# Attention values spread over partitions by DMA, and the last GELU unit moved in among the exponents

### What does this kernel compute?

```python
def layer(x):
    xn = layernorm(x)                                   # over 128 features
    return x + attention(xn) + feed_forward(xn)

def attention(x):                                       # 16 heads of 8
    q = x @ wq.T + bq
    qh = q.reshape(16, b, s, 8); kh = vh = qh           # one projection for all three
    p = softmax(qh @ kh.T / sqrt(128))
    return (p @ vh).reshape(b, s, 128) @ wu.T + bu

def feed_forward(x):                                    # ternary weights, one scale a column
    h = silu(x @ w1.T * s1) * (x @ w2.T * s2)           # 128 -> 512
    h = gelu(h @ h1.T * t1); h = gelu(h @ h2.T * t2)    # the exact GELU, 512 -> 512, twice
    return h @ w3.T * s3                                # 512 -> 128
```

### Which lines change?

The values no longer pass through TensorE. ScalarE writes the queries of each tile in another order (`spread_values`, four instructions), and 16 DMAs on the SyncE queue, 32 KB each in runs of 16 floats, bring them to the positions' partitions for all eight subs (`move_values`). The values of the eight subs have one buffer, in the space of `hf`; GpSimd sets the ones beside them. `values`, `values_out`, the pick matrix and `round_pick` are gone. So that values and keys agree, the keys' positions stand in another order, made by two transposes in the place of one.

The last hidden unit gets bank 7 and stands after the scores of group 0. In the place of its GELU, VectorE computes the argument of the tanh form (`late_argument`, four instructions), ScalarE applies Tanh after the fourth exponent (`late_tanh`), and VectorE makes the product and its two parts (`late_parts`). The Exp table is loaded ahead of that. The first down product stands after the scores of group 1, the second one inside the loop, at group 3.

```diff
     up_hi, up_lo, mid_hi, mid_lo = mem["up_hi"], mem["up_lo"], mem["mid_hi"], mem["mid_lo"]
-    q_full, v_aug, probs = mem["q_full"], mem["v_aug"], mem["probs"]
+    q_full, v_flat, probs = mem["q_full"], mem["v_flat"], mem["probs"]
+
+
+    v_aug = hf[:].rearrange("p k t -> p (k t)").rearrange("p (s n f) -> p s n f", s=SUBS, n=P // BLOCK_TOK)
     q_square = mem["o_feat"]
...
     def hidden_bank(n):
-        return bank[:, (4 + n) % 6]
+        return bank[:, 7] if n == 2 * UNITS - 1 else bank[:, (4 + n) % 6]
...
-    def values_area(s):
-        return sub_bank(s)[:, 0:P]
+    def weighted(s, h, c, g):
+        return v_aug[:, s, g * HALVES + h].rearrange("p (v b) -> p b v", b=CHUNKS)[:, c]
...
             def move_turned(s):
-                sp.wait_ge(sem["turned"], 2 * (s + 1))
+                sp.wait_ge(sem["turned"], (CHUNKS + 1) * (s + 1))
                 if s < 2:
...
                     sp.wait_ge(sem["scores_done"], 2 * HALVES * (s - RING + 1))
-                    sp.wait_ge(sem["v_done"], s - RING + 1)
                 sp.dma_start(moved_slots[s % RING].bitcast(F32), turned[:, s % 2]).then_inc(sem[f"moved{s % RING}"], 16)
+
+
+            def move_values(u):
+                sp.wait_ge(sem["v_spread"], CHUNKS * (u + 1))
+                if u == 0:
+                    sp.wait_ge(sem["gated_high_done"], UNITS - 2)
+                    sp.wait_ge(sem["gated_low_done"], UNITS - 2)
+                    sp.wait_ge(sem["gated_low_pool"], 2)
+                for n in range(P // BLOCK_TOK):
+                    sp.dma_start(v_aug[:, u * SUB:(u + 1) * SUB, n, 0:PAIR], v_flat[n * BLOCK_TOK:(n + 1) * BLOCK_TOK, u].rearrange("t m s e -> t (m s) e")
+                                 ).then_inc(sem[f"v_moved{u}"], 16)
...
             load_raw(5)
+            for u in range(TILES):
+                move_values(u)
             for s in range(SUBS):
...
             pool.memset(mem["minus_half"][:], -0.5).then_inc(sem["const_set"], 1)
-            pool.memset(v_aug[:], 1.0).then_inc(sem["ones_set"], 1)
             pool.wait_ge(sem["const_set"], 1)
...
                 for at in range(first, end, HID):
-                    if n == 1 and at == first + 2 * HID:
+                    if n == 1 and at == first + 3 * HID:
                         gated_high(1)
...
                 nc.gpsimd.tensor_tensor(low, hf[:, k], high.bitcast(F32), ALU.subtract).then_inc(sem["gated_low_pool"], 1)
+
+            def set_ones():
+                pool.wait_ge(sem["gated_high_done"], UNITS - 2)
+                pool.wait_ge(sem["gated_low_done"], UNITS - 2)
+                pool.wait_ge(sem["gated_low_pool"], 2)
+                pool.memset(v_aug[:, :, :, PAIR:], 1.0).then_inc(sem["ones_set"], 1)
...
             round_weights(3)
+            set_ones()
             general["gpsimd"](pool)
...
                 high, low = (h[:, k // KB, k % KB] for h in hidden_out[layer])
-                if n == 2 * UNITS - 1:
+                if n == 2 * UNITS - 2:
                     dve.wait_ge(sem["gelu_done"], n + 1)
...
                 nc.vector.tensor_tensor(low, hidden_bank(n), high.bitcast(F32), ALU.subtract).then_inc(sem["low_done"], 1)
+
+
+            def late_argument():
+                half_x, inner = o_tok[:, 0], o_tok[:, 1]
+                at = 4 * KB - 1
+                dve.wait_ge(sem["hidden_done"], 2 * UNITS)
+                nc.vector.tensor_scalar(half_x, hidden_bank(2 * UNITS - 1), scales[:, at:at + 1], 0.5, ALU.mult, ALU.mult).then_inc(sem["late_steps"], 1)
+                dve.wait_ge(sem["late_steps"], 1)
+                nc.vector.tensor_tensor(inner, half_x, half_x, ALU.mult).then_inc(sem["late_steps"], 1)
+                dve.wait_ge(sem["late_steps"], 2)
+                nc.vector.tensor_scalar(inner, inner, 4 * GELU_CUBE, 1.0, ALU.mult, ALU.add).then_inc(sem["late_steps"], 1)
+                dve.wait_ge(sem["late_steps"], 3)
+                nc.vector.tensor_tensor(inner, inner, half_x, ALU.mult).then_inc(sem["late_steps"], 1)
+
+
+            def late_parts():
+                half_x, inner = o_tok[:, 0], o_tok[:, 1]
+                high, low = up_hi[:, TILES - 1, KB - 1], up_lo[:, TILES - 1, KB - 1]
+                dve.wait_ge(sem["late_tanh"], 1)
+                nc.vector.scalar_tensor_tensor(out=inner, in0=inner, scalar=1.0, in1=half_x, op0=ALU.add, op1=ALU.mult).then_inc(sem["late_steps"], 1)
+                dve.wait_ge(sem["late_steps"], 5)
+                nc.vector.tensor_copy(high, inner).then_inc(sem["late_steps"], 1)
+                dve.wait_ge(sem["late_steps"], 6)
+                nc.vector.tensor_tensor(low, inner, high.bitcast(F32), ALU.subtract).then_inc(sem["low_done"], 1)
...
                 dve.wait_ge(sem["peak_spread"], 1)
-                dve.wait_ge(sem["v_done"], 1)
                 nc.vector.tensor_scalar(mem["shift"][:], project_area(0)[:, 0:1], -SCORE_SCALE, None, ALU.mult).then_inc(sem["shift_ready"], 1)
...
                 dve.wait_ge(sem["worst_flipped"], 1)
-                dve.wait_ge(sem["v_done"], 2)
                 dve.wait_ge(sem["peak_done"], 1)
...
                     dve.wait_ge(sem[f"moved{(s - 2) % RING}"], 16 * ((s - 2) // RING + 1))
-                nc.vector.transpose(turned[:, s % 2, 0].rearrange("p (h j t) -> p j h t", h=HALVES, j=NJ),
-                                    src.rearrange("p j c d -> p j (c d)").unsqueeze(2).broadcast_to([P, NJ, 2, 2 * HD])).then_inc(sem["turned"], 1)
+                for c in range(CHUNKS):
+                    nc.vector.transpose(turned[:, s % 2, 0].rearrange("p (h c t m) -> p c m h t", h=HALVES, c=CHUNKS, m=PAIRS)[:, c],
+                                        src.rearrange("p (m b) c d -> p b m (c d)", b=CHUNKS)[:, c].unsqueeze(2).broadcast_to([P, PAIRS, 2, 2 * HD])).then_inc(sem["turned"], 1)
                 nc.vector.transpose(turned[:, s % 2, 1].rearrange("p (h j t) -> p j h t", h=HALVES, j=NJ),
                                     src.unsqueeze(3).broadcast_to([P, NJ, 2, 2, HD])).then_inc(sem["turned"], 1)
-
-
-            def values_out(s):
-                dve.wait_ge(sem["v_done"], s + 1)
-                if s == 0:
-                    dve.wait_ge(sem["ones_set"], 1)
-                if s >= 2:
-                    dve.wait_ge(sem["pv_done"], HALVES * (s - 1))
-                    dve.wait_ge(sem["o_flipped"], s - 1)
-                nc.vector.tensor_copy(v_aug[:, s % 2].rearrange("p h c g v -> p (h c g) v")[:, :, 0:HD],
-                                      values_area(s).rearrange("p (n d) -> p n d", d=HD)).then_inc(sem["v_out"], 1)
...
                 gated_low(k)
-            for n in range(2 * UNITS):
+            for n in range(2 * UNITS - 1):
                 if n == 2:
...
                     peak_score()
+                if n == 12:
+                    turn(2)
                 if n == 13:
                     shift()
-                    values_out(0)
-                if n == 14:
                     raise_flag()
-                    values_out(1)
                 hidden_low(n)
-            turn(2)
+            late_argument()
             add_feed_forward(0)
+            late_parts()
             turn(3)
...
                 if s == SUBS - 3:
-                    features_out(s)
-                values_out(s + 2)
-                if s < SUBS - 3:
-                    features_out(s)
+                    ahead = dve.mark_branch_hint_location()
+                    flag = general["flagged"](dve)
+                features_out(s)
                 if s + RING < SUBS:
...
                 add_attention(s)
-            ahead = dve.mark_branch_hint_location()
-            flag = general["flagged"](dve)
             turn_outputs(SUBS - 2)
...
-            def round_pick():
-                act.wait_ge(sem["small_b_loaded"], 16)
-                nc.scalar.activation(mem["pick"][:], mem["small"][:, PICK:PICK + QUADS * HD], ACT.Identity).then_inc(sem["pick_ready"], 1)
+            def spread_values(u):
+                act.wait_ge(sem["q_added"], u + 1)
+                for c in range(CHUNKS):
+                    nc.scalar.activation(v_flat[:, u].rearrange("p m s (d c) -> p c m s d", c=CHUNKS)[:, c], q_full[:, u].rearrange("p s (m c d) -> p c m s d", m=PAIRS, c=CHUNKS)[:, c],
+                                         ACT.Identity).then_inc(sem["v_spread"], 1)
...
                                      ACT.Exp, bias=mem["shift"][:, 0:1], scale=SCORE_SCALE).then_inc(sem["exp_done"], 1)
+
+            def late_tanh():
+                act.wait_ge(sem["late_steps"], 4)
+                nc.scalar.activation(o_tok[:, 1], o_tok[:, 1], ACT.Tanh, scale=2 * GELU_SLOPE).then_inc(sem["late_tanh"], 1)
+
...
             xn_whole(0)
-            for n in range(2 * UNITS):
+            for n in range(2 * UNITS - 1):
                 gelu(n)
-                if n < 2 * UNITS - 1:
+                if n < 2 * UNITS - 2:
                     hidden_high(n)
...
                     q_high(1)
+                if n == 5:
```

(86 more changed lines are left out.)

### What did one profiled run look like?

One profiled execution on the slowest core, in us unless ns is written; L12 is line 12 of the kernel. 1 busy time (PEld: TensorE's weight loads), 2 busy tenths in 40 slices (PEclk: granted clock), 3 DMA queues, 4 the chain that ended last, 5 costly groups with the idle time before them and its releaser, 6 DMA issues.

```text
span 93.4 us, 1792 instructions; the slowest of 8 cores (92.6 to 93.4 us)
## 1 busy us (share of the span) xinstructions
PE 85.3 (91%) x662; PEld 59.1 (63%) x662; DVE 63.4 (68%) x139; ACT 70.3 (75%) x97; POOL 22.5 (24%) x34
## 2 busy tenths in 40 slices
PE   3975999989999999999999989979999999999870
PEld 3743787568888888877887656345656564565440
DVE  2378697999677999799425497057686969362730
ACT  6024579999985867756455799999999999999341
POOL 5043589995008897000000000000000000000000
PEclk9999999999999999999999999999999999999999
DMA  1979899200000050500000005500405060900102
GB/s 54 179 183 340 291 363 316 86 0 0 7 0 0 0 225 0 228 0 0 0 7 0 0 0 225 225 0 7 195 30 225 0 232 11 326 0 7 60 21 53
DMA packets 3980, 9.09 MB, mean 97 GB/s; under 512 B 384, under 2 KB 1536, under 8 KB 3712
## 3 DMA queue, kind: packets, MB, share of 16 engines
q1 hardware_dynamic: 3968, 8.94, 28.5%
HBM read 4.22 MB, written 0.52 MB: 51 GB/s over the span
## 4 chain that ended last, share of the span: by engine, by line
PE 65%; POOL 9%; DMA 7%; ACT 6%; DVE 5%; issue 3%; SPq 1%; DVEq 1%
PE bank L695 31%; PE bank L776 13%; PE bank L756 7%; DMA raw<-in_weights 7%; PE bank L742 4%; POOL w_hi L202 3%; ACT probs L569 3%; POOL up_lo L229 3%; PE bank L792 3%; PE bank L710 2%; PE bank L652 2%; PE bank L783 2%; DVE o_tok L394 1%; ACT L500 1%; POOL up_hi L224 1%
## 5 line engine op out<-in xcount | busy, mean ns | idle before, releaser
L569 ACT ACTIVATE probs<-bank,shift 128x1024 f32<-128x1024 f32 x32 | 32.8, 1119 | 0.3
L551 ACT ACTIVATE bank<-bank,small 128x512 f32<-128x512 f32 x16 | 10.6, 660 | 9.2 <-PE bank L695 9.1
L776 PE MATMUL bank<-probs,v_aug 128*32 128x256 f32 x256 | 16.9, 384 | 0.5
L695 PE MATMUL bank<-up_hi,w_hi 128*128 128x512 f32 x32 | 13.1, 410 | 0.3 <-POOL w_hi L202 0.3
L695 PE MATMUL bank<-mid_hi,w_hi 128*128 128x512 f32 x32 | 13.0, 407 | 0.0
L695 PE MATMUL bank<-up_lo,w_hi 128*128 128x512 f32 x32 | 12.6, 394 | 0.0
L695 PE MATMUL bank<-mid_lo,w_hi 128*128 128x512 f32 x32 | 12.6, 394 | 0.0
L776 PEld LDWEIGHTS bank<-probs,v_aug 128*32 128x32 f32 x256 | 7.1, 109 | 5.5 <-issue 1.4
L319 DVE TENSOR_TENSOR up_lo<-bank,up_hi 128x512 fp32r<-128x512 f32 x8 | 5.5, 688 | 4.8 <-ACT up_hi L560 4.8
L695 PEld LDWEIGHTS bank<-up_hi,w_hi 128*128 128x128 f32 x32 | 6.0, 188 | 2.5 <-POOL w_hi L202 1.0
L394 DVE STREAM_TRANSPOSE o_tok<-bank 128x512 f32<-128x512 f32 x8 | 5.7, 708 | 2.8 <-PE bank L776 2.4
(11 more groups left out here) (92 smaller groups left out, 139.3 us busy)
## 6 DMA issues: line engine op xcount, KB each, us to landing
raw<-in_weights SPq DMA_DIRECT2D x2, 1024.0 KB, 10.4
mid_hi<-rows SPq DMA_DIRECT2D x4, 512.0 KB, 3.1
xn_hi<-rows SPq DMA_DIRECT2D x2, 512.0 KB, 3.0
xn_lo<-rows SPq DMA_DIRECT2D x2, 512.0 KB, 2.9
rows<-in_x SPq DMA_DIRECT2D x2, 256.0 KB, 4.2
raw<-in_weights SPq DMA_DIRECT2D x2, 256.0 KB, 9.2
y_sum<-in_xT SPq DMA_DIRECT2D x1, 512.0 KB, 10.1
out_T<-y_sum SPq DMA_DIRECT2D x3, 128.0 KB, 3.1
```

The costliest lines, as they stand in the source:

```text
L551: nc.scalar.activation(hidden_bank(n), hidden_bank(n), ACT.Gelu, scale=scales[:, (2 + layer) * KB + b:(2 + layer) * KB + b + 1]).then_inc( ...
L569: nc.scalar.activation(probs[:, n % E_RING, half].rearrange("p g m -> p (g m)"), score_slot(2 * n + half).rearrange("p g n -> p (g n)"), A ...
L695: last = nc.tensor.matmul(hidden_bank(n), w_hi[:, at + i * HID:at + i * HID + P], h[:, u, i], start=(i == 0 and part == 0), stop=(i == KB ...
L776: last = nc.tensor.matmul(out, v_aug[:, s % 2, h, c, g], probs[:, n % E_RING, g // 2, g % 2, c * POS:(c + 1) * POS], start=(c == 0), stop= ...
```

### What were the times without the change?

| | before |
|---|---|
| time, median of 3 runs | 95.01 us (94.99 to 95.96) |
| the profiled execution's time | 95.24 us |
| its span, slowest core | 93.4 us |
| TensorE busy | 85.3 us (91%) |
| VectorE busy | 63.4 us (68%) |
| ScalarE busy | 70.3 us (75%) |
| GpSimd busy | 22.5 us (24%) |
| DMA queue of SyncE | 8.94 MB, 28.5% of the 16 engines' span |

### What was expected?

ScalarE was taken to bound the kernel from the first exponent on. 95.0 - 3.3 (earlier start) + 0.7 (Tanh) + 0.5 (second down product) = 92.9 us, 8 times in 10 between 91.6 and 95.8 us.

### Did it help?

The edit cost 3.5% of the run time.

| | before | changed |
|---|---|---|
| time, median | 95.06 us (94.99 to 95.96, 4 runs) | 99.39 us (98.71 to 100.79, 4 runs) |
| ratio to before | | 1.035, 95% interval 1.027 to 1.044 |
| the profiled execution's time | 95.24 us | 99.92 us |
| its spans by core | 92.6 to 93.4 us | 94.6 to 98.0 us |

The change makes the kernel 3.5% slower. Two of its four executions in the table (100.79 us and the profiled one of 99.92 us) were slow ones, so the ratio, and the 98.7 us with which the experiments are compared, go by the other two and one more (98.35, 98.71 and 98.86 us).

What follows compares the result with a forecast made beforehand.

Steps and rivals of the forecast that it cites:

- the price of an issue: SyncE queue: sixteen value transfers at 0.5 us per issue, as today's issues, so the queue is through near 41 us.
- In time: Keys of sub 0, behind the value transfers, land near 44 us at 0.5 us per issue, early enough.
- the way to a slower kernel: At 1 us per issue, keys land near 52.6, VectorE's third turn waits, kernel 98.5 us; slower by over 1%: 0.18.
- The early start: Ahead of the loop: without values products and last hidden unit there, the first exponent starts about 3.3 us sooner.
- The Tanh: On ScalarE between the exponents: costs 0.66 us, if Tanh needs no table of its own.
- The second down product in the loop: About 2 us of TensorE inside the loop, estimated to starve ScalarE for 0.5 us once.
- the attention loop runs at ScalarE's pace: From the first exponent on, ScalarE, not TensorE, sets the pace: 32 exponents without a gap in 33.11 us, 1.035 us each.

Runs made afterwards that it cites:

- values' half alone: Changed kernel with only the values by DMA, keys of subs 0 and 1 first; last hidden unit and down products as before: 93.64 us, ratio 0.984.

### Why was the prediction wrong?

The prediction was 92.9 us, faster than the 95.0 us of before; the kernel took 98.7 us, 3.5% slower.

**The main cause.** Sixteen value transfers were put into SyncE's queue ahead of the first key move. On core 4 they took 11.23 us to issue, the keys landed at 46.7 us, and VectorE waited 3.27 us for them with two low halves behind that wait. TensorE stood idle for 3.0 us, from 47.4 to 50.3 us, and came back at a mean granted clock of 0.59. With the key moves put ahead of the value transfers, and nothing else changed, the kernel took 94.57 us. With the queue left alone and only VectorE's waiting turn moved behind the low halves it took 94.73 us. Each of the two edits cuts the same chain, and each brings back about 4 us.

**The step that failed** is the price of an issue: "At 0.5 us each the queue is through near 41 and the keys land near 44, in time." An issue took 0.63 us and 0.04 us to the next (one of them took 1.07 us), not 0.5; the queue was through at 43.7 and the keys were there at 46.7. The 0.5 us came from one shape of key move. The key moves of another shape, of as many bytes, took 0.60 to 0.64 us to issue in the kernel before already:

```profile
L149 SPq DMA_DIRECT2D mid_hi<-rows x4: 601/620/637, 55.3 to 78.0; - x4
```

"In time" also named no reader. The first to wait for these keys is VectorE's third turn, ready at 43.5 us in the changed kernel, and not TensorE's first scores, which start at 47.67 us when only that turn is moved. So there was no slack at all, and by that sum each 0.1 us more for one of the sixteen issues makes VectorE wait 1.6 us longer. (From its own rows the prediction's two landings come to 32.4 + 8 + 3.0 = 43.4 and 32.4 + 16 + 3.0 = 51.4 us, not 44 and 52.6; the argument stays the same.)

**What stood in no term** is the clock. The prediction had named this very chain as the way to a slower kernel, VectorE's third turn included, for issues of 1 us and keys near 52.6 us, and had priced it at 98.5 us. The kernel took about that time with keys at 46.7 us, so the agreement is luck. Of the difference to the kernel with the keys first, 3.5 us on core 4, 2.0 us are the lateness and 1.5 us the clock: the unit behind the idle stretch took 3.62 us instead of 2.07. With unused products in the idle stretch and the keys as late as ever, the granted clock stayed at 1.00 and the kernel took 95.93 us, 2.8 us less; about 1 us of this is not the clock's but a gap in the attention loop that was missing in that run.

**The early start** had the right mechanism and was sized too small: 3.3 us sooner was said, and with the keys first it is 4.2 us (49.76 instead of 53.99 us). With the late keys 3.1 us were left of it. For the stretch up to the second last hidden unit the sum had only the values products in it. But the first hidden unit's GELU already starts 0.3 to 0.5 us sooner, and the units follow each other every 1.81 us instead of 1.86. In the kernel before, TensorE's first hidden unit waited for GpSimd's rounding of weights, whose order the change also moves; in the changed kernel it waits for VectorE. No run made that edit by itself, and why the units are 0.05 us shorter is open.

**The Tanh** was right: 0.66 us was said, it took 0.63 us, and no table load stands beside it. The Trainium skill, "ScalarE: Activation LUTs", section "Table sets: the hidden batching unit", lists tanh in the set of exp; the trace agrees.

**The second down product in the loop** was mis-sized: 0.5 us was said, and the two gaps behind it are 1.14 and 0.29 us, 1.4 us in all. Its 2.05 us on TensorE also hold back the output reads and the next scores. Put behind the scores of the next group, it made the kernel slower still (99.83 us). With the last unit and both down products ahead of the loop, as before, the two gaps are gone.

**That the attention loop runs at ScalarE's pace** was wrong in two places more. Two gaps of 1.06 and 0.77 us were not in the sum; each stands at a key move that landed in 5.1 us instead of 3.0, and they are there with the keys first, too. That the late landing makes the gap is shown by the cores of one execution: on the six cores of the changed kernel where the key move of sub 4 took 4.9 to 5.1 us the gap is 0.86 to 1.07 us, and on the two where it took 2.9 and 3.0 us there is none. Core 2 is one of those:

```profile
65.37 14.17 ACT L604 ACTIVATE probs<-bank,shift 128x1024 f32<-128x1024 f32 x14 [0.29 <-PE bank L785]
```

What makes the move land late is open. The run that issued these keys sooner made a larger wait of its own (106.29 us), and no run took the late landing away by itself.

**What is left.** With the queue in order, 4.2 us of earlier start on core 4 stand against 0.5 us for the Tanh, 1.4 us at the down product and 1.9 us at the late keys, and little is over: 94.57 against 95.05 us, 1.7 us above the forecast. The values' half alone, keys first, took 93.64 us. The rest of the change, the late Tanh unit with its down products, cost 0.9 us beside it.

### What carries over to other kernels?

A queue that issues in order is a resource like an engine: before putting many small transfers into it, list what stands behind them, and price each by its issue time, not by its bytes. For every wait that an instruction brings, ask who is the first engine to meet it and what stands behind it there; here it was VectorE's third turn, and not the scores that read the keys. Where TensorE may run dry for a few us, add to the sum what the next products cost at half clock, and where the slowest of eight cores counts, look at all of them: the clock cost 1.5 us on one core here and 2.1 us on another.

### What did the runs show of the hardware?

- An issue of a 32 KB transfer in runs of 64 bytes took SyncE 0.63 us, as much as the dearest of the key moves of 512 KB (0.47 to 0.57 us for one shape, 0.60 to 0.64 us for the other), while it landed sooner, 2.5 us against 3.0:

```profile
L164 SPq DMA_DIRECT2D hf<-v_flat x16: 619/630/1072, 32.4 to 43.0; - x16
...
DMA to landing us min/median/max: 2.4/2.5/2.9
```

  The Trainium skill, "DMA: Bandwidth & Descriptors", section "Why small descriptors are slow (HBM only)", says that transfers within SBUF don't suffer the penalty of small descriptors; 2.5 us for a sixteenth of the bytes of a key move neither shows nor rules out such a cost, since no transfer of 32 KB went in longer runs here. The same page, section "Issuing engines are not separate DMA queues", calls the time to initiate a DMA "usually small relative to the DMA itself". Here sixteen issues took 11.23 us and a landing 2.5 us, so in this kernel the issue was what counted.
- Two transposes of 128x256 took VectorE 0.65 us each, hardly less than one of 128x512 (0.70 us before), so the keys' new order costs VectorE about 0.45 us for each sub:

```profile
L422 DVE STREAM_TRANSPOSE rows<-q_parts 128x256 f32<-128x256 f32 x16 | 9.2, 654 | 3.3 <-DMA xn_hi<-rows 3.3
```

- Key moves of 512 KB, which landed in 2.9 to 3.4 us in the loop before, landed in 5.1 us on core 4 when a 16 KB packet of the instruction queue fell into the same stretch (66 to 72 us):

```profile
q8 instruction: 1, 0.02, 1.0%
...
xn_hi<-rows SPq DMA_DIRECT2D x1, 512.0 KB, 5.1
```

  On core 2 the same move took 3.0 us. Every key move of subs 4 and 6 that took over 4 us, in the changed kernel and in the runs with the keys first, had such a packet in its stretch. But the packet alone isn't enough: with one, these moves also landed in 3.1 to 3.4 us in the kernel before, and that of sub 4 in 3.6 us with the values' half alone. The two are seen together; no run took the instruction packet away.
